# Adding the two rotated parts of a query in PSUM, during TensorE's turn

**Profiler page.** How to read it: one execution, slowest core, us unless ns; L and a number is a source line. 1 busy time by engine, 2 the same in 40 slices (tenths; PEclk the granted TensorE clock), 3 DMA queues, 4 the chain that set the end, 5 groups by cost and what they waited for, 6 DMA issues and landing times.

```text
span 123.2 us, 3444 instructions
## 1 busy us (share of the span) xinstructions
PE 99.1 (80%) x1270; PEld 78.9 (64%) x1270; DVE 102.3 (83%) x349; ACT 73.3 (60%) x221; POOL 71.4 (58%) x107
## 2 busy tenths in 40 slices
PE   0039899999562999999269578999999999998861
PEld 0039889888452999998158356657676767675540
DVE  0399823999999999999968999999999999978421
ACT  1307619735625699939448667676767676767110
POOL 8337789899960882788800777644444444444400
PEclk9999999999999559999986999999999999999999
DMA  2986999999548542000000000000020002001111
GB/s 72 295 259 221 205 216 194 311 412 410 215 112 261 165 120 80 3 0 0 0 5 0 0 8 0 5 0 0 5 85 8 3 5 85 5 0 48 43 43 43
DMA packets 5744, 12.14 MB, mean 99 GB/s; under 512 B 1710, under 2 KB 4142, under 8 KB 4846
## 3 DMA queue, kind: packets, MB, share of 16 engines
q0 software_dynamic: 1376, 6.44, 17.3%
q1 hardware_dynamic: 3968, 4.95, 13.4%
q10 hardware_dynamic: 384, 0.53, 1.3%
HBM read 12.82 MB, written 2.62 MB: 125 GB/s over the span
## 4 chain that ended last, share of the span: by engine, by line
DVE 42%; PE 33%; issue 7%; POOL 6%; DMA 5%; ACT 4%; SPq 1%; ACTq 0%
PE PB L983 6%; POOL xboth L433 6%; DMA xn<-in_x 5%; PE PB L814 4%; DVE kg L653 4%; DVE mask L638 4%; DVE kg L552 3%; DVE vg L552 3%; PE PB L938 3%; PE PB L948 3%; PE PB L952 3%; DVE qsw L560 3%; PE PB L808 3%; PE PB L923 3%; DVE xboth L666 2%
## 5 line engine op out<-in xcount | busy, mean ns | idle before, releaser
L433 POOL TENSOR_TENSOR xboth<-xboth,rden 128x352 f32<-128x352 f32 x32 | 24.1, 773 | 27.4 <-DVE rden L659 27.4
L770 ACT ACTIVATE xboth<-kg,low 128x176 f32<-128x176 f32 x64 | 27.5, 431 | 14.2 <-DVE low L653 14.2
L653 DVE CUSTOM_DVE_ANT_0 kg<-PB,mask,rqS 128x176 f32<-128x176 f32 x64 | 21.4, 389 | 1.3 <-issue 1.2
L666 DVE COPY xboth<-PB 128x512 f32<-128x512 f32 x16 | 11.0, 688 | 3.2 <-PE PB L952 3.2
L638 DVE TENSOR_SCALAR mask<-C,lower 128x128 f32<-128x128 f32 x32 | 12.4, 430 | 0.0
L948 PE MATMUL PB<-C,xboth 128*128 128x128 f32 x32 | 10.0, 313 | 2.5 <-POOL xboth L433 1.7
L770 ACT ACTIVATION_READ_ACCUMULATOR xboth<-kg,low 128x1 f32 x64 | 12.0, 187 | 0.0
L952 PE MATMUL PB<-C,xboth 128*128 128x128 f32 x64 | 11.8, 273 | 0.0
L297 ACT COPY kT<-PB 128x384 f32<-128x384 f32 (+1 forms) x8 | 7.0, 956 | 6.3 <-PE PB L896 6.3
L938 PE MATMUL PB<-kT,qT 32*64 32x176 f32 (+2 forms) x384 | 9.7, 281 | 1.2 <-ACT kT L297 1.2
L808 PE MATMUL PB<-qsw,xn 128*128 128x128 f32 x16 | 3.6, 423 | 8.1 <-DMA xn<-in_x 8.1
(11 more groups left out here) (179 smaller groups left out, 249.6 us busy)
## 6 DMA issues: line engine op xcount, KB each, us to landing
xn<-in_x SPq DMA_DIRECT2D x2, 512.0 KB, 6.3
scratch_v<-vg SPq DMA_DIRECT2D x1, 768.0 KB, 4.3
scratch_k<-kg SPq DMA_DIRECT2D x2, 384.0 KB, 3.0
out<-xn SPq DMA_DIRECT2D x3, 256.0 KB, 2.2
wT<-in_w_qkvT SPq DMA_DIRECT2D x1, 512.0 KB, 9.0
C<-in_shape_const ACTq DMA_DIRECT2D x1, 440.0 KB, 5.3
woT<-in_w_oT SPq DMA_DIRECT2D x1, 256.0 KB, 9.8
out<-xn SPq DMA_DIRECT2D x2, 128.0 KB, 1.7
```

The lines of the kernel that those rows point to most:

```text
L433: nc.gpsimd.tensor_tensor(pr, pr, rden[:, n, 2 * j:2 * j + 2].unsqueeze(2).broadcast_to([P, 2, NPOS]), ALU.mult).then_inc(normed, 1)
L653: v.tensor_tensor_reduce(masked[:, n % 3, g, :], PB[:, g, 0:NPOS], mask[:, n, P * (g % 2):P * (g % 2) + NPOS], rqS[:, n, g:g + 1], 3e38, A ...
L666: v.tensor_copy(pT[:, n % 2, 0:512], PB[:, 4, :]).then_inc(p_main_ready, 1)
L770: a.activation(prob[:, n % 3, g // 2, SECOND * (g % 2):SECOND * (g % 2) + NPOS], masked[:, n % 3, g, :], ACT.Exp, scale=-1.0, bias=low[:, ...
```

**Starting point.**

| what | value |
|---|---|
| median of 3 runs | 126.52 us (125.0 to 126.66) |
| profiled execution, its time | 125.1 us |
| its span in the trace | 123.2 us |
| TensorE (PE) busy | 99.1 us, 80% |
| TensorE weight load (PEld) busy | 78.9 us, 64% |
| VectorE (DVE) busy | 102.3 us, 83% |
| ScalarE (ACT) busy | 73.3 us, 60% |
| GpSimd (POOL) busy | 71.4 us, 58% |
| mean granted TensorE clock | 0.958 |

**Computes.**

```python
q = einsum('btd,od->bto', x, Wq)          # 32 sequences, 32 positions, 8 heads of 32
q, k = _rms(q, q_norm_scale), _rms(k, k_norm_scale)
...
def _rope(x, pos):
    x1, x2 = x[..., :half], x[..., half:]
    return concatenate([x1 * cos - x2 * sin, x2 * cos + x1 * sin], axis=-1)
...
q = _rope(q, pos)
scores = einsum('bghtd,bgsd->bghts', qg, k_all) * SCALE   # masked to a window of 128
```

**Modification.** The addition on VectorE is left out. `qs` then holds the straight part and `qsw` the exchanged part. Each 128 x 128 block of the query's turn becomes two products with the identity in transpose form: the first, of `qs`, writes the PSUM region, and the second, of `qsw`, adds to it. `q_roped` is now signalled by `straight`, and the link that made the addition wait for it is gone.

```diff
             for n in halves:
                 q4 = qs[:, n, :].rearrange("p n (h d) -> p n h d", h=H)
                 link(swapped(qsw[:, n, :].rearrange("p n (h d) -> p n h d", h=H), q4, ropeB[:, 0, n], [P, NTILE // 2, H, 16]))
-                link(straight(q4, q4, ropeA[:, 0, n], [P, NTILE // 2, H, HD]))
-                v.tensor_tensor(qs[:, n, :], qs[:, n, :], qsw[:, n, :], ALU.add).then_inc(q_roped, 1)
+                straight(q4, q4, ropeA[:, 0, n], [P, NTILE // 2, H, HD]).then_inc(q_roped, 1)
...
                     for i in range(4):
-                        ins = t.transpose(bank[:, P * i:P * i + P], qs[:, 4 * q + i, P * tile:P * tile + P], ident)
+                        for part, rotated in enumerate((qs, qsw)):
+                            ins = t.matmul(bank[:, P * i:P * i + P], rotated[:, 4 * q + i, P * tile:P * tile + P], ident,
+                                           start=(part == 0), stop=(part == 1), is_transpose=True)
```

**Forecast.** It took TensorE to be at its limit beside VectorE, so 2.5 us of removed additions would become waiting: +0.1 us, less half of 0.5 us for the clock, about 0.2 us faster, 126.3 us, range 124.8 to 127.3 us.

**Outcome.** New time over old: 0.9865, so faster.

The changed kernel takes 124.53 us (median of 20 runs, 122.59 to 126.13), the kernel before 125.56 us (median of 20 runs, 124.34 to 127.23). The ratio is 0.9865 with a 95% interval of 0.9825 to 0.9904: by it the change makes the kernel 1.35% faster, about 1.7 us (0.0135 x 125.56 us). The medians of all 20 differ by 1.0 us, and so do the means (124.61 and 125.66 us), so the gain is best given as 1.0 to 1.7 us.

The account below looks back on a forecast made before the run.

Parts of the forecast that it names:

- So nearly all of the 2.5 us becomes waiting on VectorE.: From the query's turns to the norms: VectorE starts 2.5 us earlier but waits for banks coming 1.75 us later.
- the forecast's own sum: VectorE's copies before the norms: last value bank turned about 58.2 us, plus 0.6 us copy, ends 58.8 us, 0.1 us later.
- The size of the added turns: TensorE's query turns: going from 16 to 32 adds about 1.75 us, ending that series at about 60.0 us.
- the rival in which a pair costs double: Query turns on TensorE: all 32 cost double, about 3.5 us more, 129.5 us; slower by over 2% got 0.04.
- The clock step: After the norms' products: shorter TensorE idle keeps its clock high, VectorE's next minima about 0.5 us earlier; even chance.
- The starting point: Whole kernel before the change: 126.5 us, median of three runs, from which the forecast of 126.3 us started.
- One row: VectorE before the first attention scores: claimed busy without a gap from 39.9 to 63.8 us.

**Why the prediction was wrong.**

**The cause of the measured outcome.** The kernel became faster, by 1.0 us (medians of 20) to 1.7 us (ratio 0.9865, 0.9825 to 0.9904), because VectorE's two additions of 1.28 and 1.23 us were on the path, and the 16 added turns (transposes of 128 x 128 blocks on TensorE) took back only a part. With the additions left out and no extra turns, so that the exchanged part is missing from the scores, the kernel was 2.5 us faster (ratio 0.9805). With the 16 extra turns alone, the additions kept, it did not move (ratio 0.9981). With both, the products with the norms, for which all engines meet, came 1.43 us sooner after the start of the query's rotation, 19.55 instead of 20.98 us.

**The step that failed: "So nearly all of the 2.5 us becomes waiting on VectorE."** The forecast took TensorE to be at its limit from the turns of the queries to those of the keys, with VectorE just behind it, so that 1.75 us of added turns would leave 0.1 us of loss. That sum fits the one trace that it read, and that trace was the exception. There the turns of the values, just ahead of the query's, ended 11.78 us after the rotation's start. In the six other traces, two of them with the additions still on VectorE, they ended 10.37 to 10.45 us after it. TensorE had about 1.4 us of slack that this one execution did not show: its granted clock was at 0.50 from 40 to 46 us, 32 turns of tails took 5.55 us where they took 3.66 us at full clock, and VectorE, which set the pace, hid that. The products came at the same point, 20.98 and 20.97 us, with TensorE late and with TensorE early and 16 turns added. In the two traces of the change the clock was low for some 3 us only; that cost nothing at the value turns, as at full clock they had to wait 0.17 us for a copy on ScalarE and ended at the same point. TensorE had no idle time there, and that was read as being the limit. Busy without a gap on two engines at once leaves open which of them is the limit. The added turns told it: 16 more cost nothing while VectorE did the additions (ratio 0.9981), and 32 more on top of the change cost 3.2 us. With the value turns 1.4 us earlier, the forecast's own sum has VectorE's last copies before the norms end at 57.4 us instead of 58.7 us, 1.3 us sooner; measured from the rotation's start they ended 0.95 us sooner (17.84 instead of 18.79 us).

**Where the 2.5 us went.** On VectorE, the start of `ssq`, the sums of squares behind the rotation, came 7.49 us after the rotation's start before (47.40 less 39.91 us) and 4.91 us after it now (46.03 less 41.12 us), so 2.58 us were freed. From `ssq` to the reciprocal of the norms it then took 12.85 instead of 11.22 us (58.88 less 46.03; 58.62 less 47.40), so 1.63 us were lost again: 1.09 us are the idle times shown in brackets, all behind TensorE's turns, and the rest is mostly that a copy that had to wait takes 0.69 us, where copies in a row follow each other each 0.6 us. Last, from the reciprocal through the four spreads of the norms (`rqx`) to the products it took 0.48 us less. The sum is 2.58 - 1.63 + 0.48 = 1.43 us. The forecast had no term for the last one; the last section has what the traces show of it.

**The size of the added turns was right.** The forecast was 1.75 us for 16 more turns. The 32 of the change took 3.55 us, 51.46 to 55.01 us, so the 16 that were added took 1.8 us. The accumulating second turn costs what a plain one does; the rival in which a pair costs double, with 129.5 us, did not come. (That figure doesn't add up either: 3.5 us on top of the forecast's 126.3 us are 129.8 us.)

**The clock step was half right.** The forecast gave an even chance that a shorter idle time on TensorE would keep its clock high from 63.5 to 67 us, and 0.5 us for it. In the first trace of the change it did stay high there. Measured from the norms' products, VectorE's second group of row minima of the scores started 6.42 us later instead of 6.93 us (67.09 less 60.67; 67.82 less 60.89), 0.51 us sooner. But the low clock only moved. Table by windows of the change, where PEclk is the third number from the right:

```profile
64.00:65.00 1.00, 1.00 (x11) 1.00 (x10) 1.00 (x7) 0.91 (x5) 0.00 (x0) 1.00 0.00 0
...
69.00:70.00 1.00, 1.00 (x19) 0.67 (x26) 0.82 (x2) 0.72 (x3) 0.51 (x1) 0.50 0.00 0
70.00:71.00 1.00, 1.00 (x40) 0.64 (x26) 0.81 (x3) 0.00 (x0) 0.38 (x1) 0.50 0.00 0
71.00:72.00 1.00, 1.00 (x17) 0.75 (x10) 1.00 (x7) 0.82 (x4) 1.00 (x2) 0.50 0.09 25
```

The third group of row minima started at 70.73 us in both traces, from the products 10.06 us after and 9.84 us before, so the 0.5 us was given back in the loop. From the products to the end it took 62.3 us before and 62.4 us after the change, so in the traces the clock adds nothing to the gain. Nor do the added turns explain the high clock: with the additions left out and no turn added it was 1.00 from 62 to 66 us too, behind 1.30 us of idle time, and with 16 turns put into TensorE's idle time, which fell from 2.59 to 0.84 us, it was at 0.50 from 64 to 66 us and the time stayed (ratio 0.9998). What decided it is open. In the change's trace the clock fell near 69 us, after TensorE had waited 2.43 us, until 68.24 us, for GpSimd's scaled probabilities.

The Trainium skill says, in "TensorE: Matmul & The Clock Gate", section "What's actually happening", that the number of slow matmuls varies from run to run of the same kernel, as it depends on where the clock gate stands when the kernel starts. The traces agree that it varies: the kernel before and the one with 16 turns added to it run the same instructions up to the query's turns, and the clock was at 0.50 from 40 to 46 us in the first and at 1.00 from 40 to 48 us in the second. In the trace of the change the low stretch lay at about 42 to 45 us.

**The starting point was high.** The forecast of 126.3 us started from 126.5 us, the median of three runs; over 20 runs the kernel before takes 125.56 us. That moved the centre of the range up by 1.0 us. The measured 124.53 us lies just below its lower end of 124.8 us. The change itself was forecast as 0.2 us and is 1.0 to 1.7 us, so the start explains where the time lay and not the step that failed.

**One row was read wrongly.** The forecast called VectorE busy without a gap from 39.9 us to its row minima at 63.8 us. It was idle for 1.21 us just ahead of those. This lies behind the norms' products and changes nothing in the sum.

What stays open is how the change does in an execution like the profiled one of before, with TensorE late by 1.4 us: by the forecast's sum it should gain little there, but no trace of the change caught it. Open too is why all three traces with accumulating turns started the rotation about 1 us later than the four others (40.66 to 41.12 us against 39.51 to 40.31 us); that hides most of the 1.43 us in the spans.

**What to carry to other kernels.**

When two engines are both busy without a gap, one trace doesn't say which is the limit. Add work to each in turn: what costs nothing when doubled wasn't the limit. Doubled turns cost nothing here before the change and 3.2 us after it. Moving an operation to the other engine pays up to the slack of that engine, and the rest turns into waits; here 1.43 of 2.58 us were kept. Where the clock or the arrival of inputs shifts a whole span by more than the expected gain, compare stretches between two fixed events, not spans.

**What the runs showed of the hardware.**

**An accumulating turn costs no more than a plain one.** In float32, two accumulating 128 x 128 turns into one region start 0.11 us apart, at full clock, as do turns into different regions (16 in 1.91 us with the end of the last). VectorE's addition of the same 128 x 1024 elements took 1.23 to 1.28 us, the eight more turns that replace it 0.9 us.

**The granted clock rises during turns alone.** After 2.27 us of idle time TensorE began the turns of keys and tails at 41.25 us, all in transpose form. Table by windows of the change, PEclk again the third number from the right:

```profile
42.00:43.00 1.00, 1.00 (x8) 1.00 (x7) 0.97 (x2) 1.00 (x2) 1.00 (x1) 0.50 1.03 262
...
44.00:46.00 2.00, 2.00 (x15) 2.00 (x14) 1.97 (x3) 1.95 (x6) 1.70 (x2) 0.73 0.49 111
46.00:47.00 1.00, 1.00 (x11) 1.00 (x10) 1.00 (x2) 0.94 (x4) 0.98 (x1) 1.00 0.29 90
```

It went from 0.50, the level of 1.2 GHz, to 1.00, that of 2.4 GHz, with no other product in between. The Trainium skill says, in "TensorE: Matmul & The Clock Gate", Part 4: PE-mode transpose, that the full clock doesn't engage for transpose mode. This trace shows otherwise, and the measurement decides.

**A small VectorE operation beside a GpSimd operation ended just after it.** The four spreads of the norms, 128 x 64 each, took 1.55 us together before the change, 0.24 to 0.68 us each. GpSimd's operations beside them, timeline before the change:

```profile
59.09 0.73 POOL L394 TENSOR_TENSOR wsel<-wsel,wtmp 128x256 f32<-128x256 f32 x1
59.90 0.63 POOL L392 TENSOR_TENSOR wtmp<-subj,l1w 128x256 f32<-128x256 f32 x1
```

The spread that began at 59.19 us ended at 59.87 us, 0.05 us after GpSimd's operation (59.82 us), and the third, 59.96 to 60.58 us, again 0.05 us after one (60.53 us); the two that began as an operation of GpSimd was ending took 0.24 us each. It is so in the change (60.03 after 59.98 us), in its repeat (59.56 after 59.52 us) and with the additions left out (57.32 after 57.27 us and 58.04 after 57.98 us). GpSimd's work waits for `ssq`, so with `ssq` earlier it met fewer spreads: none after 59.98 us in the change, whose four took 1.07 us. With every pair turned twice GpSimd ended at 59.78 us, 3 us ahead of them, and they took 0.74 us. That is where the 0.48 us above comes from, as far as the traces show; no run changed GpSimd's work by itself.
